# Attention scores from bf16 operands in three parts, one head at a time, in place of fp32r in two parts and two row groups

### What is the reference?

```python
x = x + 0.5 * ffn(layernorm(x))          # x: 8 x 256 x 256
x = x + attn(layernorm(x))
x = x + 0.5 * ffn(layernorm(x))

def attn(x, Wqkv, b_qkv, Wout, b_out):   # 16 heads of 16
    q, k, v = split(x @ Wqkv.T + b_qkv)
    scores = einsum('bqhd,bkhd->bhqk', q, k) / 4 + alibi[None, :, None, :]
    p = softmax(where(causal, scores, -1e9))
    return einsum('bhqk,bkhd->bqhd', p, v) @ Wout.T + b_out

def ffn(x, ...):                         # hidden 2048, weights from packed 4-bit codes
    return (gelu(x @ Wg.T) * (x @ Wu.T)) @ Wd.T
```

### Which lines change?

Q and K are split into three bf16 parts in place of two fp32r ones. Both heads of a pair lie side by side in the free dimension of `QS` and `KS`, in the same 96 partitions (six products of parts), with three rows for the bias and three for the maximum. The scores take 99 rows and the transposed scores 102, one head after the other. The third part asks for a remainder, kept in PSUM (`qk_remainder`), a middle part on ScalarE (`qk_middle`) and a last one on VectorE (`qk_low`). The maxima are split in three as well.

```diff
-        HL = sb("HL", [P, 2, 2, S], F32R)
+        HL = sb("HL", [P, 3, 2, S], BF16)
-        QS, e = place("QS", [P, 2, PAIRS, S], F32R, region)
+        QS, e = place("QS", [P, 2, PAIRS, 2, S], BF16, region)
...
             def stack_rows(j, t):
-                for part, done in ((0, qk_hi), (1, qk_lo)):
-                    sp.wait_ge(done, 2 * (2 * j + t) + 2)
-                    for g, which in enumerate(((0, 0, 1), (0, 1, 0))[t]):
-                        for a in range(2):
-                            if which == part:
-                                row = 64 * a + HD * g
-                                sp.dma_start((QS, KS)[t][row:row + HD, j % 2].bitcast(F32),
-                                             HL[:, a, part, :].bitcast(F32)).then_inc(stk[t], 16)
+                for part, done, n in ((0, qk_hi, 2), (1, qk_mid, 1), (2, qk_lo, 1)):
+                    sp.wait_ge(done, n * (2 * j + t + 1))
+                    for g, which in enumerate(((0, 0, 1, 0, 2, 1), (0, 1, 0, 2, 0, 1))[t]):
+                        if which == part:
+                            sp.dma_start((QS, KS)[t][HD * g:HD * g + HD, j % 2], HL[:, part]).then_inc(stk[t], 16)
             def max_rows(c, hf):
                 sp.wait_ge(mt_copied, 2 * c + hf + 1)
-                for a in range(2):
-                    sp.dma_start(QS[64 * a + 50:64 * a + 52, c % 2, HALF * hf:HALF * hf + HALF, :].bitcast(F32),
-                                 MT[8 * a:8 * a + 8, :].bitcast(F32)).then_inc(m_rows, 16)
+                sp.dma_start(QS[6 * HD + 3:6 * HD + 6, c % 2, HALF * hf:HALF * hf + HALF], MT[:]).then_inc(m_rows, 16)
...  ScalarE: after qk_high in step 0 (t = 1), after the second exponential and p_high in step 2 (t = 0)
+            def qk_middle(j, t):
+                act.wait_ge(qk_rest, 2 * (2 * j + t) + 2)
+                act.activation(HL[:, 1].rearrange("p a s -> p (a s)"), ps[:, MISC, :], ACT.Copy).then_inc(qk_mid, 1)
...  VectorE: qk_remainder where qk_low stood; qk_low behind the second maxima in step 0, at the end of step 2
-            def qk_low(j, t):
+            def qk_remainder(j, t):
                 q = 2 * j + t
                 for a in range(2):
                     dve.wait_ge(qk_hi, 2 * q + 2)
-                    dve.scalar_tensor_tensor(out=HL[:, a, 1, :], in0=ps[:, MISC, S * a:S * a + S],
-                                             scalar=bqk_s[:, 2 * t + a:2 * t + a + 1], in1=HL[:, a, 0, :].bitcast(F32),
-                                             op0=ALU.add, op1=ALU.subtract).then_inc(qk_lo, 1)
+                    part = ps[:, MISC, S * a:S * a + S]
+                    dve.scalar_tensor_tensor(out=part, in0=part, scalar=bqk_s[:, 2 * t + a:2 * t + a + 1],
+                                             in1=HL[:, 0, a, :], op0=ALU.add, op1=ALU.subtract).then_inc(qk_rest, 1)
+            def qk_low(j, t):
+                dve.wait_ge(qk_mid, 2 * j + t + 1)
+                dve.tensor_tensor(HL[:, 2].rearrange("p a s -> p (a s)"), ps[:, MISC, :],
+                                  HL[:, 1].rearrange("p a s -> p (a s)"), ALU.subtract).then_inc(qk_lo, 1)
...  negative_max: four operations in place of two (high part, remainder, middle part, low part)
-                    r = slice(64 * a, 64 * a + 50)
-                    pe.matmul(ps[:, SCORE + a, 0:256], QS[r, b, p, P:2 * P], KS[r, b, p, 0:2 * P], start=True, stop=False,
-                              skip_group_check=True)
-                    pe.matmul(ps[:, SCORE + a, 256:384], QS[r, b, p, 0:P], KS[r, b, p, 0:P], start=False, stop=False,
+                    r = slice(0, 6 * HD + 3)
+                    pe.matmul(ps[:, SCORE + a, 0:256], QS[r, b, p, a, P:2 * P], KS[r, b, p, a, 0:2 * P], start=True,
+                              stop=False, skip_group_check=True)
+                    pe.matmul(ps[:, SCORE + a, 256:384], QS[r, b, p, a, 0:P], KS[r, b, p, a, 0:P], start=False, stop=False,
                               skip_group_check=True)
...  transpose_max: a bf16 matmul against the bf16 identity, 24 columns of NM, in place of a four-byte transpose of 16
...  scores_t: as scores, with 102 rows
```

More of the change, by code:

```diff
@@ L91, in macaron_kernel @@
         shift = sb("shift", [P, 1], F32)
-        mx = sb("mx", [P, 2, 2, 2, HALF], F32)
-        NM = sb("NM", [P, 2, 2, 2, 2, HALF], F32)
+        mx = sb("mx", [P, 2, 2, HALF, 2], F32)
+        mr = sb("mr", [P, 2, HALF, 2], F32)
+        NM = sb("NM", [P, 2, 2, 3, HALF, 2], BF16)
         rc = sb("rc", [P, 8], F32)
@@ L103, in macaron_kernel @@
         auxs, e = place("auxs", [P, S], F32, cursor[0] - 2 * 2 * 384 * 4)
-        auxr, _ = place("auxr", [P, S], F32R, e)
+        auxr, _ = place("auxr", [P, S], BF16, e)
         Ph = sb("Ph", [P, 2, 2, 384], F16)
@@ L109, in macaron_kernel @@
         CT = sb("CT", [P, 2, KT, S], F32R)
-        MT = sb("MT", [16, S], F32R)
+        MT = sb("MT", [24, S], BF16)
         region = (cursor[0] + 31) // 32 * 32
-        QS, e = place("QS", [P, 2, PAIRS, S], F32R, region)
-        KS, end = place("KS", [P, 2, PAIRS, S], F32R, e)
+        QS, e = place("QS", [P, 2, PAIRS, 2, S], BF16, region)
+        KS, end = place("KS", [P, 2, PAIRS, 2, S], BF16, e)
         pk, e = place("pk", [P, 2, CH], I32, region)
@@ L167, in macaron_kernel @@
         qk_hi = sem("qk_hi")
+        qk_rest = sem("qk_rest")
+        qk_mid = sem("qk_mid")
         qk_lo = sem("qk_lo")
@@ L255, in _ @@
                     sp.dma_start(bo_sb[:], bout.partition_broadcast(P)).then_inc(wa_in, 16)
-                    sp.dma_start(auxs[:], aux.rearrange("r h s -> (r h) s")).then_inc(wa_in, 16)
+                    sp.dma_start(auxs[0:6 * H], aux.rearrange("r h s -> (r h) s")).then_inc(wa_in, 16)
             sp.wait_ge(w_lo, 2 * len(ROUNDS))
@@ L260, in _ @@
             sp.wait_ge(wa_hi, 4)
-            for a in range(2):
[L262 to L266, removed]
-            def stack_rows(j, t):
-                for part, done in ((0, qk_hi), (1, qk_lo)):
-                    sp.wait_ge(done, 2 * (2 * j + t) + 2)
-                    for g, which in enumerate(((0, 0, 1), (0, 1, 0))[t]):
-                        for a in range(2):
-                            if which == part:
-                                row = 64 * a + HD * g
-                                sp.dma_start((QS, KS)[t][row:row + HD, j % 2].bitcast(F32),
-                                             HL[:, a, part, :].bitcast(F32)).then_inc(stk[t], 16)
+            for b in range(2):
+                sp.dma_start(KS[6 * HD:6 * HD + 6, b], auxr[0:6 * H]).then_inc(aux_st, 16)
+                sp.dma_start(QS[6 * HD:6 * HD + 3, b], auxr[3 * H:6 * H]).then_inc(aux_st, 16)
+            def stack_rows(j, t):
+                for part, done, n in ((0, qk_hi, 2), (1, qk_mid, 1), (2, qk_lo, 1)):
[3 more added lines that the diff above has]
+                            sp.dma_start((QS, KS)[t][HD * g:HD * g + HD, j % 2], HL[:, part]).then_inc(stk[t], 16)
             def max_rows(c, hf):
                 sp.wait_ge(mt_copied, 2 * c + hf + 1)
-                for a in range(2):
-                    sp.dma_start(QS[64 * a + 50:64 * a + 52, c % 2, HALF * hf:HALF * hf + HALF, :].bitcast(F32),
-                                 MT[8 * a:8 * a + 8, :].bitcast(F32)).then_inc(m_rows, 16)
+                sp.dma_start(QS[6 * HD + 3:6 * HD + 6, c % 2, HALF * hf:HALF * hf + HALF], MT[:]).then_inc(m_rows, 16)
             def store(f):
@@ L415, in qk_high @@
                     act.wait_ge(qk_ready, 2 * q + 2)
-                    act.activation(HL[:, a, 0, :], ps[:, MISC, S * a:S * a + S], ACT.Identity,
+                    act.activation(HL[:, 0, a, :], ps[:, MISC, S * a:S * a + S], ACT.Identity,
                                    bias=bqk_s[:, 2 * t + a:2 * t + a + 1]).then_inc(qk_hi, 1)
+            def qk_middle(j, t):
+                act.wait_ge(qk_rest, 2 * (2 * j + t) + 2)
+                act.activation(HL[:, 1].rearrange("p a s -> p (a s)"), ps[:, MISC, :], ACT.Copy).then_inc(qk_mid, 1)
             def v_first(j):
@@ L434, in max_copy @@
                 if k > 0:
-                    act.wait_ge(m_rows, 32 * k)
-                act.activation(MT[:], ps[0:16, MISC, 0:S], ACT.Copy).then_inc(mt_copied, 1)
+                    act.wait_ge(m_rows, 16 * k)
+                act.activation(MT[:], ps[0:24, MISC, 0:S], ACT.Copy).then_inc(mt_copied, 1)
             def exps(c, p):
@@ L477, in _ @@
                         qk_high(c + 1, 1)
+                        qk_middle(c + 1, 1)
                     if u == 1 and batch(c - 1):
@@ L505, in _ @@
                         p_high(c, 2 * u + 1)
+                    if u == 2 and batch(c + 2):
+                        qk_middle(c + 2, 0)
                     if f == 0 and odd and u == 2:
@@ L510, in _ @@
                         act.activation(WO[:, 0, :, :], wos[:], ACT.Copy).then_inc(wa_hi, 1)
-                        act.activation(auxr[:], auxs[:], ACT.Copy).then_inc(wa_hi, 1)
```

(54 more changed lines are left out.)

### Where does the old version spend its time?

One profiled execution on the slowest core, in us unless ns is written; L12 is line 12 of the kernel. 1 busy time (PEld: TensorE's weight loads), 2 busy tenths in 40 slices (PEclk: granted clock), 3 DMA queues, 4 the chain that ended last, 5 costly groups with the idle time before them and its releaser, 6 DMA issues.

```text
span 797.1 us, 13021 instructions
## 1 busy us (share of the span) xinstructions
PE 731.5 (92%) x5152; PEld 617.5 (77%) x5152; DVE 433.7 (54%) x861; ACT 410.4 (51%) x574; POOL 137.8 (17%) x126
## 2 busy tenths in 40 slices
PE   2898899899998998998998998998998999999997
PEld 1677788787787787787787787787777878888886
DVE  7788643465554656455566555566454644344333
ACT  2444433224665656756756756756757672233322
POOL 4444200110212212212212212211212120000000
PEclk9999999899998999999999999999999999999999
DMA  6421003306006005005005005005100000000000
GB/s 211 152 80 54 10 2 40 40 1 79 3 2 80 2 2 75 8 2 74 9 2 71 11 2 75 7 2 72 35 2 1 2 27 1 1 1 28 1 1 26
DMA packets 23011, 25.80 MB, mean 32 GB/s; under 512 B 2408, under 2 KB 19624, under 8 KB 22952
## 3 DMA queue, kind: packets, MB, share of 16 engines
q1 hardware_dynamic: 22952, 24.98, 17.0%
HBM read 9.83 MB, written 2.10 MB: 15 GB/s over the span
## 4 chain that ended last, share of the span: by engine, by line
PE 64%; DVE 12%; ACT 8%; DMA 7%; issue 5%; SPq 4%; POOL 1%; DVEq 0%; ACTq 0%
PE ps L755 35%; PE ps L791 5%; PE ps L793 5%; PE ps L794 5%; DMA QS<-HL 4%; SPq L275 4%; DVE T L590 3%; ACT L446 3%; ACT Pf L446 2%; DMA KS<-HL 2%; PE ps L853 2%; PE ps L858 2%; DVE dT L573 2%; PE ps L890 2%; PE ps L895 2%
## 5 line engine op out<-in xcount | busy, mean ns | idle before, releaser
L755 PE MATMUL ps<-yT,WG 128*128 128x512 f32 x768 | 209.1, 408 | 3.3 <-issue 1.7
L755 PE MATMUL ps<-yT,WU 128*128 128x512 f32 x768 | 203.4, 401 | 0.5 <-DVE T L590 0.5
L408 ACT ACTIVATE ih<-T 128x512 fp32r<-128x512 f32 x128 | 80.9, 632 | 189.9 <-DVE T L590 189.9
L755 PEld LDWEIGHTS ps<-yT,WU 128*128 128x128 f32 x768 | 143.3, 191 | 30.7 <-DVE T L590 1.0
L755 PEld LDWEIGHTS ps<-yT,WG 128*128 128x128 f32 x768 | 138.3, 193 | 29.3 <-ACT T L404 2.5
L791 PE MATMUL ps<-WD,ih 128*128 128x256 f32 x512 | 151.0, 295 | 9.4 <-DVE il L594 9.4
L590 DVE TENSOR_TENSOR T<-ps,T 128x512 f32<-128x512 f32 x128 | 88.1, 688 | 120.0 <-PE ps L755 113.3
L404 ACT ACTIVATE T<-ps 128x512 f32<-128x512 f32 x128 | 76.7, 599 | 136.6 <-PE ps L755 136.1
L794 PE MATMUL ps<-WD,il 128*128 128x256 f32 x512 | 145.0, 283 | 0.0
L793 PE MATMUL ps<-WD,ih 128*128 128x256 f32 x512 | 144.7, 283 | 0.0
L594 DVE TENSOR_TENSOR il<-T,ih 128x512 fp32r<-128x512 f32 x128 | 91.8, 717 | 51.8 <-ACT ih L408 51.6
(11 more groups left out here) (95 smaller groups left out, 791.6 us busy)
## 6 DMA issues: line engine op xcount, KB each, us to landing
QS<-HL SPq DMA_DIRECT2D x48, 128.0 KB, 4.5
KS<-HL SPq DMA_DIRECT2D x48, 128.0 KB, 4.5
out<-X SPq DMA_DIRECT2D x8, 256.0 KB, 2.3
X<-in_x SPq DMA_DIRECT2D x1, 1536.0 KB, 10.8
pk<-in_gate_pk SPq DMA_DIRECT2D x4, 256.0 KB, 2.9
sc<-in_gate_sc SPq DMA_DIRECT2D x4, 256.0 KB, 2.9
pk<-in_up_pk SPq DMA_DIRECT2D x4, 256.0 KB, 2.9
sc<-in_up_sc SPq DMA_DIRECT2D x4, 256.0 KB, 3.1
```

The lines of the kernel that those rows point to most:

```text
L408: act.activation(ih[:, N % 2, :], T[:, N % 2, :], ACT.Copy).then_inc(hi_done, 1)
L755: mm = pe.matmul(out, w[:, a, kt, col], b(kt), start=(kt == 0 and j == 0), stop=(kt == KT - 1 and j == 2))
```

### How long did it take before?

| | |
|---|---|
| time, median of 3 (lowest to highest) | 795.18 us (794.03 to 796.28) |
| profiled execution: its own time, its span | 798.89 us, 797.1 us |
| granted TensorE clock, mean | 0.985 |
| TensorE matmul busy | 731.5 us (92%) |
| VectorE busy | 433.7 us (54%) |
| ScalarE busy | 410.4 us (51%) |
| GpSimd busy | 137.8 us (17%) |
| chain that ended last | PE 64%, DVE 12%, ACT 8%, DMA 7%, issue 5%, queue 4% |

### What was expected?

The prediction took TensorE, at 92% of the span, to bound the kernel. Matmul groups -4, transposes -1.5 and added work +3 us gave -2.5 us, hence 793 us, range 785 to 802.

### What happened to the run time?

The edit hardly moved the run time (+0.34%).

The changed kernel takes 798.24 us (median of 11 executions, 796.37 to 802.04) against 795.74 us (793.37 to 797.75) for the kernel before on the same chips: ratio 1.0034, 95% interval 1.0018 to 1.0049. It is slower by a third of a per cent.

The account below looks back on a forecast made before the run.

Parts of the forecast that it names:

- The matmul group becomes 0.05 us shorter (0.61 to 0.56): Attention score groups, 1,280 columns per pair: 0.61 us now, 0.56 with one head at a time; 6.4 us over 128 groups.
- The transposes of the maxima give 1.5 us: The 32 four-byte transposes of the maxima, 271 ns each, become bf16 matmuls and give about 1.5 us.
- The chain in step 0 gets about 1 us longer, and the wait for the K rows swallows much of it: At a batch's start, maxima to exponential takes about 1 us longer; the 0.63 us K-row wait swallows a good part.
- 4 of the 6.4 us saved lie where TensorE is the limit: Of 6.4 us saved over 128 score groups, perhaps 4 us lie where TensorE is the limit.
- 0.4 us per batch for the added work, 3 us in all: Added ScalarE and VectorE passes and maxima operations, both projections: 0.4 us per batch left, 3 us over eight batches.
- The way to slower, a third part that misses its turn in the queue and a VectorE blocked on ScalarE: Late third part, blocked VectorE holding up products: 1.2 us per batch more, 802 us; chance of slower overall 0.32.

### Why was the prediction wrong?

The forecast was 2.5 us faster, 793 us; the kernel came out 2.5 us slower, 798.24 against 795.74 us, inside the stated range of 785 to 802. The main cause: the added work makes TensorE stand still longer once per batch, for the exponential in step 0 (2.68 us in place of 1.73), and at the end of that wait or within 1 us behind it its granted clock falls to half for about 3.4 us, oftener than before. Such a fall costs 1.2 to 1.7 us: with it one batch took 59.95 us, and 58.73 with the same chain and the wait partly filled, while two batches without a fall took the same, to 0.03 us, whether the wait was filled or not. When TensorE merely repeated six matmuls in that wait, with all else in place, the changed kernel went from 798.24 to 791.61 us and its clock from 0.983 to 0.995. With the same filling the kernel before went from 796.09 to 793.91 us. So the change is worth 2.3 us at an equal clock, and the clock turns this into a loss of 2.5 us. The kernel before shows the clock's price by itself: its eight later executions at a clock of 0.987 took 798.0 us in the median, the twelve at 0.996 took 795.2.

That the 2.3 us lie so near the 2.5 us of the forecast is in part luck. The saving of a group was three times the forecast, and a far smaller share of it arrived.

Point by point:

- *The matmul group becomes 0.05 us shorter (0.61 to 0.56).* Right in kind, mis-sized: the distance between two products with a group of scores between them fell from 2.10 to 1.94 us. The group itself went much as forecast, from 0.53 to 0.48 us to the next product's start. What was left out is the stretch ahead of it: from the start of the product ahead to the start of the group it was 455.66 - 454.09 = 1.57 us in the old kernel and is 1.46 us in the new one.
- *The transposes of the maxima give 1.5 us.* The size is right for their duration: they went from 271 to 223 ns each, 32 x 0.048 = 1.5 us of duration; no run set them apart.
- *The chain in step 0 gets about 1 us longer, and the wait for the K rows swallows much of it.* Right: 0.88 us longer, and the time from the first K stacking to the next batch's first scores was 8.65 us before and 8.85 us after, where the clock stayed up. Another 0.2 us came from the stackings of Q ahead of it (9.49 to 9.70 us from the first of them to K's first).
- *4 of the 6.4 us saved lie where TensorE is the limit.* The share was too high, for a gain that was three times as large. 128 groups at about 0.15 us make some 19 us, 2.4 us per batch. With the clock up in both kernels (both with the wait filled) one batch followed in the traces became 0.35 us shorter: 0.27 us longer from its first Q stacking to the next batch's first scores, and 0.62 us shorter from there to the next Q stacking. Over six batches the mean gain is 0.3 us. From the first Q stacking to the next batch's first scores, 18.1 of a batch's 59 us, the stacking DMAs set the pace and TensorE's saving turns into waiting. For K this is shown: with VectorE's last-part pass and the negation of the maxima moved behind the gating product the kernel took 791.95 us, and 787.26 with fewer of K's rows stacked besides. For Q it is read from the trace alone, where ScalarE waits for those DMAs ahead of K. In the other 41 us, too, only 0.3 to 0.7 us of about a dozen groups' saving arrive. Waits for the exponential that grow there are in the trace, but no run tested how much they take.
- *0.4 us per batch for the added work, 3 us in all.* This is the step that failed. It priced a longer wait by its length, less what another wait absorbs. By that rule the term was right: with the clock up, 0.2 us per batch behind the first K stacking and 0.2 us ahead of it. What it put at nothing is the clock behind the wait: filling the wait gave back 6.6 us in the changed kernel and 2.2 us in the old one.
- *The way to slower, a third part that misses its turn in the queue and a VectorE blocked on ScalarE.* The six K issues of the changed kernel take about 3.79 us in most batches, as before (4.12 and 4.38 us in two), and no wait for K's rows is left in its trace, so nothing missed its turn that mattered. VectorE did come late in step 0, but by one pass and two small operations more of its own: its operation on the gating product starts 3.03 us after the first K stacking in place of 2.15. In step 2 VectorE does wait for ScalarE's middle pass, but the stretch that holds this step took 40.11 us with both passes left out and 40.23 us with them (and the two operations of step 0 moved).

The Trainium skill (TensorE: Matmul & The Clock Gate, Part 1) says that TensorE's clock is gated by how busy the engine has lately been, and drops to 1.2 GHz when it idles; among its advice (Why this matters for your kernels) is to avoid idle gaps between bursts of matmuls. The trace agrees in kind: the granted clock is 0.50 behind the wait of 2.68 us. But this wait is shorter than the gaps that the advice names, and the clock fell at five of seven of them; for this kernel the measurement decides. Part 3 of that page of the Trainium skill has matmuls in different row groups run concurrently. For the fp32r pairs here they start together, but the pair of 256 columns takes 380 ns each in place of 283, and the whole group is slower than one head after the other in bf16; for this kernel the measurement decides.

### What carries over to other kernels?

A wait of TensorE has two prices, its length and the clock behind it. Where a change lengthens one wait, look in windows of 1 us at the granted clock just behind it, before and after, even if the wait is off the path by its length; then take work off what it waits for, or put matmuls into it. When two kernels differ by under 1%, compare the median granted clock of their timed executions ahead of the spans: here the two profiled spans (797.1 and 796.1 us, clocks 0.985 and 0.984) had the opposite sign of the medians (795.74 and 798.24 us), because one profile had caught an unusually low clock.

Count the same batch between fixed marks (DMA issue, dependent matmul, next issue) in both traces. Batches in which the clock behaves alike agree to a few hundredths of a microsecond, when the total time varies by over 4 us between executions. Compare batches with a fall of the clock and batches without one apart: that gives the price of a fall.

### What did the runs show of the hardware?

- The clock's fall can come late: TensorE was idle from 435.7 to 438.4 at a granted clock of 1.00, and the clock was 0.50 only from about 439.4 to 442.8, when it worked. Of the five falls at this place in the trace, three began 0.4 to 1.0 us behind the wait and two in its last 0.1 and 0.4 us.
- The price is in the executions too: the kernel before took 798.0 us at a mean clock of 0.987 (eight executions) and 795.2 at 0.996 (twelve).
- It isn't certain: of the seven waits of 2.3 us or more for the exponential in step 0 of the changed kernel, five came with a fall. With VectorE's last-part pass and the negation of the maxima moved behind the gating product, the same waits were 1.8 us or less and none was followed by a fall; one fall came there behind another wait, of 2.06 us. The profiled execution of the kernel before, with waits of 1.6 to 1.7 us at that place, had three behind them. What decides between them is open.
- A 256-column matmul of an fp32r pair in two row groups takes 380 ns, the bf16 one over 102 rows 275 ns, and the group's stretch falls from 2.10 to 1.94 us: two row groups bought nothing here.
- The six stackings of 128 KB each take as long to issue from bf16 tiles (3.79 us) as from fp32r ones (3.78), but in the batch at 484 to 500 us the slowest lands 5.6 us after its issue in place of 5.4. The bytes are the same; the cause is open.
